# Weight transforms, loads and the last 512 columns of a two-layer sandwich block: moved and split

### Which function is being tuned?

```python
def _L0_attn_ref(x, W_q, W_kv, W_o):
    q  = (x @ W_q.T).reshape(B, S, 16, 128)
    kv = (x @ W_kv.T).reshape(B, S, 16, 128)
    qf  = _l2_normalize_complex(jnp.fft.fft(q, axis=-1))
    kvf = _l2_normalize_complex(jnp.fft.fft(kv, axis=-1))
    kvf = jnp.cumsum(kvf, axis=1)
    values_hat = jnp.fft.ifft(qf * kvf, axis=-1).real.reshape(B, S, D)
    return values_hat @ W_o.T

def _L0_ffn_ref(x, W, b, lora_A, lora_B, gate_w, gate_b):
    base = x @ W.T + b
    logits = x @ gate_w.T + gate_b
    topk_logits, topk_idx = jax.lax.top_k(logits, 2)
    gates = jax.nn.softmax(topk_logits, axis=-1)
    delta_all = einsum('nd,erd->ner', x, lora_A), then einsum('ner,eor->neo', ., lora_B)
    return base + sum(delta_all[topk_idx] * gates)

x = x + _layernorm(_L0_attn_ref(_layernorm(x), W_q, W_kv, W_o))
x = x + _layernorm(_L0_ffn_ref(_layernorm(x), W, b, lora_A, lora_B, gate_w, gate_b))
```

### What was edited?

- More PSUM banks for the first 16 groups of transforms (`FIRST_FOLDS`); the BONES constant is loaded at the start.
- `xt` blocks 1 and 2 are loaded and used in 8 pieces instead of 4. In block 0, set 1 lags three pieces behind set 0, and the fourth transform follows the second piece instead of the first.
- The transforms of set 2, (2,0) and (2,1), before at the end of block 2 and within block 3, are now ahead of block 2 and inside it, with their centerings in block 1 and ahead of block 2; raw loads that they free come earlier.
- In the output projection, the first part of (tile 1, quarter 0) changes places with (tile 0, quarter 3).
- W chunks 14 and 15, the bias and the first three x1 tiles start after the first and second quarter of tile 15 instead of after its last; the feed-forward's tile 0 then multiplies all 16 chunks at once, `lora_mm(0)` comes in the middle of `ffn_mm(1, 0)`, and `lora_turn(1)` ahead of `ffn_norm(0)`.
- The last 512 columns of the last tile are multiplied as two halves in two banks; statistics of that tile are taken by 256 columns (`ST8`); it is stored in five pieces.

```diff
+    t_bones = l_const[1].start(sp, BONES[:, :], bones_d.ap())
...
-    NPART = [8, 4, 4, 4]
+    NPART = [8, 8, 8, 4]
...
+    FIRST_FOLDS = [4, 5, 6, 7, 0, 1, 2, 3, 4, 5, 6, 7, 4, 5, 6, 7]
     FOLD = [4, 5, 6]
+
+    def fold_bank():
+        n = nfold[0]
+        return FIRST_FOLDS[n] if n < 16 else FOLD[n % 3]
...
     for b in range(4):
         i0, i1 = 2 * b, 2 * b + 1
         n = NPART[b]
-        strips = []
-        if b == 3:
-            strips = [(lambda g=g: fold_w(("w", 2, 1), g)) for g in range(4)]
+        lag = 3 if b == 0 else 1
         if b >= 1:
             evacuate(i0 - 1)
             square(i0 - 1)
-        part(i0, 0)
-        if b == 0:
+        if b == 2:
             for g in range(4):
-                fold_w(first[3], g, act if g % 2 == 0 else dve)
-        if b >= 1:
-            norm(i0 - 2)
-            invert(i0 - 2)
-            normalize(i0 - 2)
-        for k in range(1, n):
+                fold_w(("w", 2, 0), g, both(g))
+            raw_load(("w", 3, 0))
+            center(("w", 2, 1))
+        for k in range(n):
             part(i0, k)
-            if strips:
-                strips.pop(0)()
-            part(i1, k - 1)
-            if strips:
-                strips.pop(0)()
-            if b >= 1 and k == 1:
+            if b == 0 and k == 1:
+                for g in range(4):
+                    fold_w(first[3], g, both(g))
+            if b >= 1 and k == 0:
+                norm(i0 - 2)
+                invert(i0 - 2)
+                normalize(i0 - 2)
+            if k >= lag:
+                part(i1, k - lag)
+            if b >= 1 and k == n // 2 - 1:
                 norm(i1 - 2)
                 invert(i1 - 2)
                 normalize(i1 - 2)
-            if b == 2 and k >= 2:
-                center(("w", 2, k - 2))
+            if b == 2 and k == 2:
+                for g in range(4):
+                    fold_w(("w", 2, 1), g, both(g))
+                raw_load(("w", 3, 1))
+                raw_load(("o", 0, 0))
+                raw_load(("o", 1, 0))
         evacuate(i0)
         square(i0)
-        if b == 2:
-            for g in range(2):
-                fold_w(("w", 2, 0), g)
-        part(i1, n - 1)
-        if b == 2:
-            for g in range(2, 4):
-                fold_w(("w", 2, 0), g)
-            raw_load(("w", 3, 0))
+        if b == 1:
+            center(("w", 2, 0))
+        for k in range(n - lag, n):
+            part(i1, k)
         if b == 3:
-            raw_load(("w", 3, 1))
-            raw_load(("o", 0, 0))
-            raw_load(("o", 1, 0))
+            center(("w", 3, 0))
             norm(i0)
             invert(i0)
-            center(("w", 3, 0))
...
-    for t, nn in ((0, 1), (0, 2), (0, 3), (1, 0)):
+    for t, nn in ((0, 1), (0, 2), (1, 0), (0, 3)):
         out_mm(t, nn, early)
...
         if t == 15:
             t_bbt = l_bbt.start(pool, BBT, bbt_d.ap())
+            pool.wait(y_tok[(15, 0)])
+            w_load(14)
+            w_load(15)
+            sp.wait(y_tok[(15, 0)])
+            t_bias = l_bias.start(sp, BIAS, bias_d.ap())
+            sp.wait(y_tok[(15, 1)])
+            for k in range(3):
+                x1r_load(k)
         attn_norm(t)
         next_norm(t)
...
-    ffn_mm(0, 0, early)
-    ffn_mm(0, 1, early)
+    ffn_mm(0, 0, every)
+    ffn_mm(0, 1, every)
     lora_head(0)
-    ffn_mm(0, 2, early)
-    ffn_mm(0, 3, early)
-    for nn in range(4):
-        ffn_mm(0, nn, late)
+    ffn_mm(0, 2, every)
+    ffn_mm(0, 3, every)
     lora_head(1)
     lora_turn(0)
-    ffn_mm(1, 0, every)
+    ffn_mm(1, 0, every[:8])
     for nn in range(4):
         lora_mm(0, nn)
     ffn_half(0, 0)
     ffn_half(0, 1)
+    ffn_mm(1, 0, every[8:])
+    lora_turn(1)
     ffn_norm(0)
     x1r_load(3)
-    lora_turn(1)
...
+    def last_quarter(t):
+
+        toks = []
+        for h, bk in enumerate((fbank(t, 3), 6)):
+            lo = 3 * 512 + h * 256
+            pe.wait(bank_free[bk])
+            for c in every:
+                pe.do(lambda e, c=c, bk=bk, lo=lo: e.matmul(
+                    bank(bk, 0, 256), VH[:, c * 2048 + t * 128:c * 2048 + (t + 1) * 128],
+                    wchunk(c, lo, lo + 256), start=(c == 0), stop=False))
+            toks.append(pe.mark(lambda e, bk=bk, lo=lo: e.matmul(
+                bank(bk, 0, 256), XAST[t % 2], BBT[:, lo:lo + 256], start=False, stop=True)))
+        return toks
...
+        arrivals = [(f_tok[(t, 2)], bank(fbank(t, 2)), 1024, 1536),
+                    (toks[0], bank(fbank(t, 3), 0, 256), 1536, 1792),
+                    (toks[1], bank(6, 0, 256), 1792, 2048)]
+        for tok, src, lo, hi in arrivals:
+            dve.wait(tok)
+            dve.do(lambda e, src=src, lo=lo, hi=hi: e.tensor_add(y[:, lo:hi], src, BIAS[:, lo:hi]))
             dve.drain()
...
+        parts = [(0, 512), (512, 1024), (1024, 1536), (1536, 1792), (1792, 2048)]
```

More of the change, by code:

```diff
@@ L135, in build_nc @@
     IDENT = nc.alloc_sbuf_tensor("IDENT", [HD, HD], BF16)
-    SM = nc.alloc_sbuf_tensor("SM", [128, 144], F32)
+    SM = nc.alloc_sbuf_tensor("SM", [128, 176], F32)
     RAW = [WK[:, i * 2048:(i + 1) * 2048] for i in range(4)]
@@ L188, in build_nc @@
     W8 = SM[:, 104:112]
+    ST8 = SM[:, 120:168]
     NM1 = SM[:, 112:113]
@@ L283, in fold_w @@
         i = raw_slot[job]
-        b = FOLD[nfold[0] % 3]
+        b = fold_bank()
         pe.wait(t_phit, centered[job], bank_free[b])
@@ L484, in build_nc @@
     sp.wait(xt_landed[0][-1])
-    t_bones = l_const[1].start(sp, BONES[:, :], bones_d.ap())
     t_sgn = l_const[2].start(sp, SGN, sgn_d.ap())
@@ L495, in part, with both @@
         project(i, [(r, c) for c in range(k * n, (k + 1) * n) for r in range(2)], fills)
+    def both(f):
+        return act if f % 2 == 0 else dve
     for b in range(4):
@@ L696, in transpose_xn, with x1r_load @@
         xnt_ready[t] = (l_xnt.name, l_xnt.sem, l_xnt.count)
+    l_bias = Landing(nc, "bias")
+    l_x1r = [Landing(nc, "x1r%d" % i) for i in range(3)]
+    l_out = [Landing(nc, "out%d" % i) for i in range(3)]
+    x1r_landed = {}
+    x1r_free = [None] * 3
+    out_stored = [None] * 3
+    def x1r_load(t):
+        sp.wait(x1_stored[t], x1r_free[t % 3])
+        x1r_landed[t] = l_x1r[t % 3].start(sp, X1R[t % 3], x1s_d.ap()[t * 128:(t + 1) * 128, :])
     early = list(range(14))
@@ L739, in build_nc @@
             x_load(t + 1)
[L740 to L760, removed]
     xat_ready = {}
@@ L838, in ffn_half @@
         dve.drain()
-        for k in range(2):
-            ch = 2 * half + k
-            dve.do(lambda e, k=k, ch=ch: e.bn_stats(ST[:, 6 * ch:6 * ch + 6], y[:, k * 512:(k + 1) * 512]))
+        st, w = (ST, 512) if t < NT - 1 else (ST8, 256)
+        for k in range(1024 // w):
+            ch = half * (1024 // w) + k
+            dve.do(lambda e, k=k, ch=ch: e.bn_stats(st[:, 6 * ch:6 * ch + 6], y[:, k * w:(k + 1) * w]))
     def ffn_norm(t):
@@ L856, in ffn_norm, with last_tile_end @@
         out_stored[t % 3] = l_out[t % 3].start(sp, out_d.ap()[t * 128:(t + 1) * 128, :], y)
-    def last_tile_end(t):
-        y, x1 = Y[t % 3], X1R[t % 3]
[L862 to L866, removed]
+    def last_quarter(t):
[10 more added lines that the diff above has]
+        return toks
+    def last_tile_end(t, toks):
+        y, x1 = Y[t % 3], X1R[t % 3]
+        arrivals = [(f_tok[(t, 2)], bank(fbank(t, 2)), 1024, 1536),
[4 more added lines that the diff above has]
+            dve.do(lambda e, src=src, lo=lo, hi=hi: e.tensor_add(y[:, lo:hi], src, BIAS[:, lo:hi]))
             dve.drain()
-            dve.do(lambda e, cs=cs, ch=ch: e.bn_stats(ST[:, 6 * ch:6 * ch + 6], y[:, cs]))
+            for k in range(lo // 256, hi // 256):
+                dve.do(lambda e, k=k: e.bn_stats(ST8[:, 6 * k:6 * k + 6], y[:, k * 256:(k + 1) * 256]))
         dve.drain()
-        t_rs = rstd(dve.mark(lambda e: e.bn_aggr(MV, ST)), MV[:, 1:2], LV, RS)
+        t_rs = rstd(dve.mark(lambda e: e.bn_aggr(MV, ST8)), MV[:, 1:2], LV, RS)
         dve.wait(t_rs)
@@ L875, in last_tile_end @@
         act.wait(t_nmr, x1r_landed[t])
+        parts = [(0, 512), (512, 1024), (1024, 1536), (1536, 1792), (1792, 2048)]
         dve.do(lambda e: e.tensor_scalar(x1[:, 0:512], x1[:, 0:512], NMR, None, ALU.add))
         dve.drain()
[L878 to L883, removed]
+        for n, (lo, hi) in enumerate(parts):
+            if n > 0:
+                dve.wait(act.mark(lambda e, lo=lo, hi=hi: e.activation(
+                    x1[:, lo:hi], x1[:, lo:hi], AF.Identity, bias=NMR)))
+            tok = dve.mark(lambda e, lo=lo, hi=hi: e.scalar_tensor_tensor(
+                y[:, lo:hi], y[:, lo:hi], RS, x1[:, lo:hi], ALU.mult, ALU.add))
             sp.wait(tok)
-            final.append(l_fin[ch].start(sp, out_d.ap()[t * 128:(t + 1) * 128, cs], y[:, cs]))
+            final.append(l_fin[n].start(sp, out_d.ap()[t * 128:(t + 1) * 128, lo:hi], y[:, lo:hi]))
     final = []
-    l_fin = [Landing(nc, "fin%d" % i) for i in range(4)]
-    ffn_mm(0, 0, early)
```

(17 more changed lines are left out.)

### What did one profiled run look like?

One profiled execution on the slowest core, in us unless ns is written; L12 is line 12 of the kernel. 1 busy time (PEld: TensorE's weight loads), 2 busy tenths in 40 slices (PEclk: granted clock), 3 DMA queues, 4 the chain that ended last, 5 costly groups with the idle time before them and its releaser, 6 DMA issues.

```text
span 1015.1 us, 14019 instructions; the slowest of 8 cores (1008.6 to 1015.1 us)
## 1 busy us (share of the span) xinstructions
PE 979.7 (97%) x5072; PEld 468.3 (46%) x5072; DVE 588.5 (58%) x846; ACT 342.4 (34%) x573; POOL 54.8 (5%) x106
## 2 busy tenths in 40 slices
PE   3989999999999999999999999999998999999996
PEld 2444444444444444444444444444444444444442
DVE  3134765455554456555467777666675656557565
ACT  5256666766667755656330000000000000000001
POOL 5000000000000000000001000000100000000000
PEclk9999999999999999999999999999998999999999
DMA  9995545565565222220085878877985233132222
GB/s 133 168 164 91 87 86 110 104 108 87 87 115 104 63 42 42 42 37 7 21 296 116 174 153 154 155 149 147 175 155 176 77 111 123 65 125 97 91 104 83
DMA packets 65667, 112.22 MB, mean 111 GB/s; under 512 B 37184, under 2 KB 45376, under 8 KB 63040
## 3 DMA queue, kind: packets, MB, share of 16 engines
q0 software_dynamic: 14688, 51.42, 32.9%
q1 hardware_dynamic: 50912, 59.91, 19.3%
HBM read 120.79 MB, written 33.55 MB: 152 GB/s over the span
## 4 chain that ended last, share of the span: by engine, by line
PE 89%; DMA 6%; DVE 2%; issue 1%; ACT 1%; DVEq 1%; SPq 0%; POOL 0%; ACTq 0%; POOLq 0%
PE PS L357 40%; PE PS L634 21%; PE PS L819 20%; DMA XT<-xt 4%; PE PS L291 3%; PE PS L771 1%; PE PS L315 1%; PE PS L826 1%; PE PS L396 1%; DMA XT<-wos 1%; DMA XT<-bias 1%; DMA WK<-wkv 1%; ACT WK L258 0%; DVEq L81 0%; SPq L695 0%
## 5 line engine op out<-in xcount | busy, mean ns | idle before, releaser
L357 PE MATMUL PS<-XT,WK 128*128 128x512 bf16 x2048 | 482.6, 380 | 3.2 <-DMA XT<-xt 3.2
L357 PEld LDWEIGHTS PS<-XT,WK 128*128 128x128 bf16 x2048 | 196.1, 98 | 220.0 <-issue 5.8
L634 PE MATMUL PS<-XT,VH 128*128 128x512 bf16 x1024 | 221.5, 379 | 1.3 <-DMA XT<-wos 1.3
L819 PE MATMUL PS<-WK,VH 128*128 128x512 bf16 x896 | 205.1, 381 | 0.0
L634 PEld LDWEIGHTS PS<-XT,VH 128*128 128x128 bf16 x1024 | 100.1, 98 | 122.3 <-issue 1.7
L819 PEld LDWEIGHTS PS<-WK,VH 128*128 128x128 bf16 x896 | 86.9, 98 | 101.3 <-issue 2.1
L389 DVE TENSOR_TENSOR WK<-WK 128x1024 bf16<-128x1024 bf16 x60 | 41.5, 692 | 151.6 <-ACT WK L381 147.6
L646 ACT ACTIVATE SM<-SM 128x1 f32<-128x1 f32 x48 | 14.2, 295 | 270.0 <-DVE SM L682 108.0
L273 ACT ACTIVATE WK<-PS 128x512 bf16<-128x512 f32 x120 | 70.4, 592 | 61.8 <-PE PS L291 60.4
L835 DVE TENSOR_TENSOR XT<-PS,XT 128x1024 f32<-128x1024 f32 x31 | 38.0, 1224 | 57.7 <-PE PS L802 51.2
L381 ACT ACTIVATE WK<-PS 128x1024 bf16<-128x1024 f32 x60 | 61.4, 1024 | 29.1 <-PE PS L357 25.7
(11 more groups left out here) (77 smaller groups left out, 600.0 us busy)
## 6 DMA issues: line engine op xcount, KB each, us to landing
out<-XT SPq DMA_DIRECT2D x15, 1024.0 KB, 4.8
WK<-wkv POOLq DMA_DIRECT2D x16, 512.0 KB, 6.4
WK<-wq POOLq DMA_DIRECT2D x16, 512.0 KB, 6.2
WK<-wot POOLq DMA_DIRECT2D x16, 512.0 KB, 8.4
wos<-VH SPq DMA_DIRECT2D x32, 256.0 KB, 8.6
XT<-wos SPq DMA_DIRECT2D x4, 2048.0 KB, 9.9
WK<-x POOLq DMA_DIRECT2D x16, 512.0 KB, 7.9
x1s<-WK SPq DMA_DIRECT2D x16, 512.0 KB, 4.6
```

The lines of the kernel that those rows point to most:

```text
L357: return e.matmul(bank(bk + r), WF[s % 3][:, c * 256 + r * 128:c * 256 + (r + 1) * 128], XT[:, b * 8192 + c * 512:b * 8192 + (c + 1) * 512 ...
L634: return e.matmul(bank(bk), VH[:, c * 2048 + t * 128:c * 2048 + (t + 1) * 128], XT[:, nn * 8192 + c * 512:nn * 8192 + (c + 1) * 512], star ...
L819: pe.do(lambda e, c=c: e.matmul(bank(bk), VH[:, c * 2048 + t * 128:c * 2048 + (t + 1) * 128], wchunk(c, nn * 512, (nn + 1) * 512), start=( ...
```

### How long did it take before?

| | before |
|---|---|
| median of 3 runs (lowest to highest) | 1017.5 us (1017.07 to 1018.07) |
| profiled execution: time, span of the slowest core | 1017.06 us, 1015.1 us |
| spans of the 8 cores | 1008.6 to 1015.1 us |
| TensorE busy (its span share) | 979.7 us (97%) |
| VectorE / ScalarE busy | 588.5 us (58%) / 342.4 us (34%) |
| granted TensorE clock, 770 to 775, 775 to 780, 780 to 785 us | 0.97, 0.50, 0.85 |
| granted TensorE clock, 20 to 150 us | 1.00 |
| projection matmul (L357), 2048 of 128x512 | 380 ns each in the records, one per 216 ns when they stream |
| sum of a raw piece (L258, ScalarE), its read-out, subtraction (L262, VectorE) | 1.9 us, 0.19 us, 0.75 us |
| evacuation of a slot (L381, ScalarE) | 1.02 us |
| add (L866) and statistics (L868) of 512 columns of the last tile, VectorE | 0.69 us each |

### What was expected?

TensorE is 97% busy, so only its waits, slow stretches and the tail can be won. 1.5 + 1.56 + 1.26 + 6.7 + 0.6 = 11.6 us, 1017.5 to 1005.9 us, called 1006.3 for another slowest core; range 1003 to 1010 us.

### Did it help?

Change in run time: -0.36%.

| | before | after |
|---|---|---|
| median of 8 runs | 1017.94 us | 1013.94 us |
| lowest run | 1017.07 us | 1012.02 us |
| ratio of the undisturbed runs, 95% interval | | 0.9964 [0.9953, 0.9975] |
| profiled execution: time, span of the slowest core | 1017.06, 1015.1 us | 1013.86, 1012.2 us |

What follows compares the result with a forecast made beforehand.

Steps and rivals of the forecast that it cites:

- the feed-forward part: Feed-forward's beginning: bias and W start some 10 us earlier, copy goes ahead of the norm; gain 6.7 us.
- the old stall: Feed-forward's beginning: TensorE stood 4.18 us until 775.75 before lora_mm(1), then low clock put at 2.6 us; both would go.
- The other parts of the change: First blocks of x, Output projection and Tail together: 4.9 us forecast.
- another core: End of the kernel: the slowest core may be another one, so 1006.3 us was said instead of 1005.9.
- The forecast's way to be slower: Centering wait past 4 us drops clock; early loads delay transposes, feed-forward keeps its stall: about 1020 us; slower: 0.02.
- First blocks of x: Kernel's start: 3.2 us of xt waits go, net 1.5 us after a new wait; centering of (3,0) gives 1.56.
- the new wait for the centering of (2,0): First blocks of x: the moved transform needs a centering that starts after slot 2's evacuation; about 2.5 us lost.
- Output projection: Fourteen matmuls of tile 1 come first, so TensorE's wait for the last quarter of wos goes: 1.26 us.
- Tail: After the last matmul: last add and statistics on half the columns, less a fifth piece's cost; gain 0.6 us.

### Why was the prediction wrong?

The kernel after takes 0.9964 of the time before, 1013.94 us against 1017.94; forecast were 1006.3 us and a range of 1003 to 1010. The direction was right; the forecast gain was almost three times the measured one.

**The main cause: a new wait for W chunks 14 and 15 at the feed-forward's beginning, on half of the cores.** The forecast put the feed-forward part at 6.7 us: the old stall of 4.18 us before tile 1's low-rank matmul and 2.6 us of low clock behind it would go. They did go, on every core. The step that failed was "Bias and W now start some 10 us earlier and the copy goes ahead of the norm: 6.7 us": it counted how much earlier the loads start and not how much earlier they are needed, and it put the time that they take to land at nothing new. Before, tile 0 multiplied chunks 14 and 15 after all others, 13 us after its first matmul. In the change it takes all 16 chunks quarter by quarter, and needs chunk 14 after 3.0 us. Counted from that first matmul, the loads start some 10 us earlier (on core 6 9.7 us ahead of it instead of 0.7 us behind), and the deadline is also 10 us earlier. So chunk 14 had 12.7 us to land where it had had 12.3. But issued that early, behind x tile 15 and the load of bbt (a constant of the low-rank update, as large as one piece of W), the two pieces took longer: before, the later one landed 7.2 to 10.4 us after issue, after the change 10.6 to 16.2 us, 14.5 and more on the four cores that waited. On cores 1, 3, 5 and 7 TensorE waited 2.1, 4.3, 2.3 and 3.6 us for them, and on three of these cores the granted clock was 0.60 to 0.82 in 750 to 758 us, where the other cores had 1.00. With tile 0 in its two passes again and all else of the change kept, the feed-forward of TensorE took 251.3 us on all eight cores and the kernel 0.9916 of the time before: 4.9 us less than with the whole change. With the whole feed-forward part undone it took 0.9963, as much as with it. So the part was worth nothing on the slowest core, and about 4.8 us without that one piece of it. The other parts of the change gave 3.8 us of the 4.9 that were forecast for them.

**A price read from one core.** The 6.7 us were right for the core they were read from. Core 6, the slowest before, went from 258.2 to 251.3 us in the feed-forward, 6.9 us, and from 1015.1 to 1003.9 us in all, 11.2 us: nearly the whole sum. But the old stall was 3.1 to 4.2 us over the cores, and even an undisturbed feed-forward saves only 4.5 us on the mean core (255.9 to 251.3 us). The time before the feed-forward, 745.3 to 749.2 us, differed too. The forecast thought of "another core" as slowest and allowed 0.4 us for it; the four undisturbed cores ended near 1004 us and the slowest, core 7, at 1012.2. Of its 8.3 us behind core 6, 5.6 are in the feed-forward, 1.9 in the output projection and 0.9 ahead of it.

**Why W was late.** The forecast's way to be slower had the early loads delay the transposes and the old stall stay. That isn't what happened: the transposing DMA of row tile 14 did take up to 13.1 us instead of 10.6 at most, but no engine's wait for it reached TensorE, the old stall vanished even on the slow cores, and with the bias and x1 loads put late again the waits for W remained, up to 5.2 us (ratio 0.9956). One load ahead of W in its own queue is shown to matter: with the load of bbt moved behind W, the last piece of W landed at most 13.6 us after issue, the waits for it fell to 1.18 us at most and the ratio to 0.9916. The Trainium skill, "DMA: Bandwidth & Descriptors", section "Two DMAs through the same engine are not ordered", states that descriptors of one queue on an engine start in order; the traces agree with it: x tile 15, bbt and W landed in the order of their issue on every core, and with bbt behind W the longest wait was 1.18 us against 4.3. The rest of the delay stays open (with W issued at the old time, nothing new ahead of it, the last piece took at most 10.5 us). Which core of a pair is late looks like sharing: in the profiled execution each pair (0,1), (2,3), (4,5), (6,7) had one core near 1004 us and one at 1008.5 to 1012.2 us. The Trainium skill, "HBM Reference", section "Specifications (TRN2)", states that two neighbouring cores share one memory's bandwidth. No run took one core of a pair away, so this is not shown.

**First blocks of x: 3.1 us forecast, 1.7 measured** (mean start of the output projection 524.9 us before, 523.2 after). On core 6 it was 2.4 us. The waits for xt (1.99 and 1.22 us on core 6) and for the centering of (3,0) (1.56 us) went as forecast, and the new wait for the centering of (2,0) was 2.52 us on six cores, 2.56 and 2.78 on the others, forecast as 2.5. Missing was what follows such a wait: in 55 to 60 us the granted clock fell, to 0.50 at the lowest, on seven of eight cores, where before it did on one. Core 3 kept its clock and went from that wait's end to the last weight transform of block 2 in 7.20 us, core 7 did not and took 8.61 (54.12 to 61.32, 54.69 to 63.30). The 1.4 us are as large as the missing part, but no run took the clock's fall away alone; and the waits for xt that went were only 2.5 us on the mean core, not 3.2. The forecast had tied a lower clock to a wait of over 4 us, from the one stall of 4.18 us that it had read; in the same trace the stalls of 3.09 us on cores 1 and 7 had been followed by a clock of 0.50 too, and that of 3.09 us on core 3 had not. Calling that centering earlier cut the wait only to 0.7 to 2.7 us, since its weight piece lands late, behind the pieces of x.

**Output projection: 1.26 us forecast.** The wait for the last quarter of wos went on all five cores that had it (0.4 to 1.3 us). But core 7, the slowest, waited 1.76 us at 581 us for PSUM banks: a transposing DMA issued at 553.46 landed only at 574, and VectorE stood 10.7 us for it. It cost core 7 1.9 us of output projection (223.1 us against 221.2). Such waits of 0.3 to 2.8 us came on no core of the kernel before, on two after the change and on up to three cores of its variants, but on none in two variants whose program is the same up to there. The long landing itself is no news of the change: in the kernel before, the transposing DMA issued at 552 to 556 us already took 17.0 to 18.0 us on five cores. The waits came only where it took 19.1 us or more. Whether the change makes those likelier stays open.

**Tail: 0.6 us forecast, 0.6 measured** (9.1 us from the last matmul to the end before, 8.5 after).

Put together, the forecast was right for core 6, from which its prices were read (11.2 us), and wrong for the metric. The other three cores without a late load gained 4.7 to 8.9 us.

### What carries over to other kernels?

When a load is moved up, write down its deadline beside its start: a change that also moves up the first use may gain nothing, and the second pass over the last pieces cost no matmul time here (251.3 us with it and, where nothing was late, without). When the cores share a memory, price a change on each core's own rows, and ask which core will be last afterwards; here the median core's span fell by 5.3 us (1011.9 to 1006.6) and the slowest one's by 2.9. Look at what is issued just ahead of an urgent load in its queue: moving one load of the same size behind W brought W's latest landing from 16.9 to 13.6 us after issue.

### What did the runs show of the hardware that had not been expected?

- A pause of TensorE of 2.5 to 2.8 us was followed by a granted clock under 1.00 (of the levels 1.2 and 2.4 GHz) on seven of eight cores of the kernel after, while one, with 2.52 us, kept 1.00. With the centering called earlier and pauses of 0.7 to 2.7 us, five of eight kept it. In four more runs with the same order up to there, and pauses of 2.5 to 3.9 us, it fell on 25 of 32 cores; so the pause's length alone does not tell. The Trainium skill, "TensorE: Matmul & The Clock Gate", section "What's actually happening", says that a clock gate is set by how busy the array has been recently; the trace agrees in kind.
- The same two loads of W landed at most 16.1 us after issue on core 7 and 10.6 on core 6 of one execution.
- A transposing DMA took as little as 4.2 us, mostly under one row tile's 13.8 us; the one issued between 549 and 557 us took 17 us or more on three to seven cores of every run's profiled execution, before the change too, and 20.5 us on core 7 after it (553.46 to 574.0).
